# Keys for the maximum moved ahead, constant loads spread over the first chunks, and the last two chunks reordered, in a streaming attention kernel

## The chip, the cores and the metric

The kernel runs on one core of a Trainium2 chip. The metric is the device time of one execution in microseconds; the lower, the better. Beside the time of whole executions there is a profile of one execution, whose times count from the start of its span.

## What is computed

The reference is one block of a network on 128 rows `x` of width 256: cross attention of these rows over a context of 12544 rows, then a small self-attention without softmax, then a layer of 8 experts of which each row takes one. Nearly all of the work is the cross attention, 16 heads of 16 columns:

```python
q = proj(xq, Wq); k = proj(xk, Wk); v = proj(xv, Wv)
dot = scaling * jnp.einsum('bmhf,bnhf->bhmn', q, k)
attn = jax.nn.softmax(dot, axis=-1)
out = jnp.einsum('bhmn,bnhf->bmhf', attn, v)
return jnp.einsum('bmhf,ehf->bme', out, Wo_hf) + bo
...
x = x + _L0_xattn_ref(_layernorm(x, axis=-1), ctx_1024, ctx_1024, ...)
x = x + _L0_attn_ref(_layernorm(x, axis=-1), ...)
x = x + _L0_ffn_ref(_layernorm(x, axis=-1), ...)
```

## The kernel before

**Chunks.** The context is streamed in 49 chunks (`NCH`) of 256 rows. Chunks 0 to 8 are written out (`HEAD`), 32 run in a loop of four per turn, and the last eight (`TAIL`) are written out again. For each chunk SP loads `ctx_f`; ACT and POOL split it into two fp16 halves, `ctx_hi` and `ctx_lo`; PE forms keys into `k_ps` and values into `v_ps` from products of the halves; ACT and DVE split the keys into `k_hi` and `k_lo`; DVE copies the values to `v_st`; and SP writes the keys' halves by three DMAs into `kst`, the stacked keys, whose semaphore PE awaits before a chunk's first scores. Scores go from `kst` and `q_st` to `s_ps` (four groups a chunk, two for each of two banks), ACT turns each group into `weights_f` by Exp, and PE adds weights times values to `o_ps`.

**The order within a chunk `c`** is written by hand in `body` of each engine's pass. PE: score groups 0 and 1 of `c`; the first part of the projections (keys of `c+2` and values of `c+1`, in pairs on two halves of the array); score group 2; the second part; score group 3; then weighted sums 2 and 3 of `c-1`, and 0 and 1 of `c`. The first part starts only when DVE has taken the last keys and values out of PSUM (`k_lo` of `c+1`, `v_st` of `c`). DVE: `v_st` of `c+1`, `k_lo` of `c+2`, then side work. SP: the three stacking DMAs of `c+2` (after `k_hi` and `k_lo`), the context of `c+5`, then side loads. SP's DMAs all go to one queue, in the order of issue.

**Side loads and side work.** `weight_loads` (L336) issues ten loads of what the later layers need, all on the semaphore `rows`: in chunk 0 the rest of `consts`, `wo` (256 KB), `w1` (768 KB), `w2` (256 KB) and `wg`; in chunk 1 `b1_rows` and `b2_t`, which go element by element; in chunk 2 three broadcast biases of 128 KB each. `DOWN_AT` puts a load of 1 MB of expert weights (`m2`) into `stage` in chunks 1, 5, 41 and 45; DVE splits it in two halves two and three chunks later (`dve_experts`). `dve_centring` takes the mean out of six weight rows or tiles, one each in chunks 3 to 8; the first waits for all ten `rows` loads.

**The beginning.** `pe_pass` turns the queries, forms keys of chunk 1 for its first half of columns (`pe_keys(…, 1, 0)`), then the products for the maximum of the first 32 keys (`pe_first_max`, L615), which wait for `q_st` from DVE and ACT, then keys of chunk 1, second half, and values of chunk 0, first half. DVE reduces the products to row maxima; with these in `q_rep` PE turns the queries a second time (L558).

**The end.** In chunk 47 PE has no keys left to form. It does weighted sums 2 and 3 of chunk 46, then score group 0 of chunk 48, weighted sum 0 of 47, score group 1 of 48, weighted sum 1 of 47. ACT may write weights group `i` of chunk 48 once the weighted sum that last read the same buffer is done; `act_weights` awaits a count for that.

In the names that the trace shows, buffer numbers are left out: `w_sb` is `w1_sb` or `w2_sb`, `b_sb` is `b2_sb`, `b_t` is `b2_t`, `b_rows` is `b1_rows`, `m_hi` and `m_lo` are the halves of expert weights.

Of the kernel before, what the change touches and what calls it, by code (L numbers as in the profile page):

```python
# [30 lines left out]
P = 128  # L31
T = 128
D = 256
# [5 lines left out]
NCH = S // CH  # L39
# [6 lines left out]
Q4 = 4  # L46
# [58 lines left out]
def perceiver_kernel(nc, x, ctx_t, wq, wk, wv, wo, bo, w1, b1c, b1v, w2, b2, wg, m1, m2, consts, out):  # L105
    with ExitStack() as ctx:
# [230 lines left out]
        def weight_loads(sp, c):  # L337

            if c == 0:
                sp.dma_start(c_sb[:, EARLY:], consts[:, EARLY:]).then_inc(pro("rows"), 16)  # L340
                for dst, src in ((wo_sb[:, :, 0:D], wo), (w1_sb[:, :, :], w1), (w2_sb[:, :, 0:D], w2), (wg_sb[:, :, :], wg)):
                    sp.dma_start(dst, src).then_inc(pro("rows"), 16)
            if c == 1:
                sp.dma_start(b1_rows[::EW, :], b1c.rearrange("p c -> c p"), allow_slow_non_contiguous=True).then_inc(pro("rows"), 16)
                sp.dma_start(b2_t[:, :], b2.rearrange("o (e p) -> (o p) e", p=P), allow_slow_non_contiguous=True)\  # L345
                  .then_inc(pro("rows"), 16)
            if c == 2:
                for dst, src in ((bo_sb, bo), (b1v_sb, b1v), (b2_sb, b2)):
                    sp.dma_start(dst[:, 0:D], src.to_broadcast([P, D])).then_inc(pro("rows"), 16)

        def expert_load(sp, it):

# [272 lines left out]
        def pe_pass(pe, s, first):  # L625
# [4 lines left out]
            if first:  # L630
                pe.wait_ge(pro("cleared"), CLEARED)
                pe_first_keys(pe)
                pe.wait_ge(pro("q_first"), 1)
                pe_turn_queries(pe, pro, q_first, q_tp_first)
                pe_warm(2)
                pe_keys(pe, s, c, 1, 0)
                pe.wait_ge(pro("q_st_a"), 1)
                pe.wait_ge(pro("q_st_b"), 1)
                pe.wait_ge(pro("kst_first"), 16)
                pe_first_max(pe)  # L640
                pe_keys(pe, s, c, 1, 1)
                pe.wait_ge(pro("wv_lo"), 1)
                pe_values(pe, s, c, 0, 0)
                pe.wait_ge(pro("q_rep"), 2)
            else:
                for k in range(2):
                    for m in range(KT):
                        pe_keys(pe, s, c, k, m)
                pe_values(pe, s, c, 0, 0)
            pe.wait_ge(s("row_max"), 1)  # L650
            pe_turn_queries(pe, s)
            if first:
                pe_clear([0, 1])
            pe_values(pe, s, c, 0, 1)

            def body(c):
# [4 lines left out]
                if c.has(AHEAD):  # L661
                    pe_projections(pe, s, c, 0)
                    pe_scores(pe, s, c, 2)
                    pe_projections(pe, s, c, 1)
                    pe_scores(pe, s, c, 3)
                elif c.has(1):
                    for t in range(KEYT):
                        pe_values(pe, s, c, 1, t)
                    for i in (2, 3):
                        pe_scores(pe, s, c, i)  # L670
                if c.has(-1):
                    for i in (2, 3):
                        pe_weighted(pe, s, Chunk(c.u - 1, c.it), i)
# [1 line left out]
                    for i in (2, 3):  # L675
                        pe_scores(pe, s, c, i)
                for i in (0, 1):
                    if c.it is None and c.u == NCH - 2:
                        pe_scores(pe, s, Chunk(NCH - 1), i)
                    pe_weighted(pe, s, c, i)  # L680
            chunks(pe, body)
            for i in (2, 3):
# [26 lines left out]
        def act_weights(act, s, c, i):  # L709
            act.wait_ge(s("scores"), Q4 * c.n(0) + (i + 1))  # L710
            back = 1 if i < 2 else 2
            if c.has(-back):
                act.wait_ge(s("weighted"), Q4 * c.n(-back) + (i + 1))
            nc.scalar.activation(weights_of(c, i)[:, :], s_ps[i % 2][:, :], ACT.Exp).then_inc(s("weights"), 1)  # L714

# [103 lines left out]
        def dve_pass(dve, s, first):  # L819
# [34 lines left out]
            def body(c):  # L854
                if c.has(1):
                    dve_values(dve, s, c, 1)
                if c.has(AHEAD):
                    dve_keys(dve, s, c, AHEAD)
                if first and c.it is None and 3 <= c.u < HEAD:
                    dve_centring(dve, c.u - 3)  # L860
                if first:
                    dve_experts(dve, c)
            chunks(dve, body)
# [657 lines left out]
```

## Time and profile before

| what | us |
|---|---|
| median of three executions | 329.05 (328.52 to 329.25) |
| the profiled execution | 330.3 |
| its span, first to last instruction | 328.4 |
| PE busy in the span | 313.3 (95%) |
| ACT busy | 247.8 (75%) |
| DVE busy | 149.3 (45%) |

The profiled execution's time is 1.9 us more than its span, and 1.25 us (0.4%) over the median of the three. Chunks are told apart by the start of their first score group on PE: 25.82 us for chunk 2, 34.00, 41.16, 46.66 and 53.31 us for chunks 3 to 6, 264.21 us for one of the last.

### The profile page before, as it was taken

The page shows a single profiled execution, that of the slowest core. Times are in us where ns is not written, and L with a number is a line of the kernel's source. Part 1 is how long each engine was busy: PE and PEld are TensorE (multiplying, and loading weights), DVE is VectorE, ACT ScalarE, POOL GpSimd, SP SyncE. Part 2 cuts the span into 40 slices and gives each one's busy share as a digit, 9 for nine tenths or more (in the row PEclk, how much of TensorE's full clock was granted, in tenths as well). Part 3 has the DMA queues.
Part 4 walks back from the last instruction along what each step waited for, and adds up shares of the span by engine and source line. Part 5 has one row for each costly group of instructions (what it writes and reads, how often), then busy time and mean ns, then how long its engine had stood idle before and what let it go on. Part 6 is the DMA issues. An engine that isn't in the chain of part 4 may idle for free.

```text
span 328.4 us, 16998 instructions
## 1 busy us (share of the span) xinstructions
PE 313.3 (95%) x7412; PEld 264.9 (81%) x7412; DVE 149.3 (45%) x292; ACT 247.8 (75%) x321; POOL 66.6 (20%) x73
## 2 busy tenths in 40 slices
PE   8898889999899999999999999999999999989894
PEld 4687778888798988888888888888888888757462
DVE  7622186572451533634525427244245272634671
ACT  6596687898798989898889898988898988741130
POOL 7421113121121212121212121212121211002000
PEclk9999799999999999999999999999999999999999
DMA  6539745545527346455363373553633733409300
GB/s 184 161 93 288 240 137 192 185 130 189 185 83 262 105 132 236 134 185 178 109 255 112 125 242 125 166 197 118 243 124 117 257 115 96 151 2 365 151 2 23
DMA packets 35706, 52.49 MB, mean 160 GB/s; under 512 B 6740, under 2 KB 26964, under 8 KB 33620
## 3 DMA queue, kind: packets, MB, share of 16 engines
q1 hardware_dynamic: 35380, 51.76, 47.6%
q8 instruction: 28, 0.46, 0.6%
q10 hardware_dynamic: 288, 0.20, 0.2%
q14 instruction: 10, 0.08, 0.1%
HBM read 32.52 MB, written 0.13 MB: 99 GB/s over the span
## 4 chain that ended last, share of the span: by engine, by line
PE 84%; DVE 5%; DMA 3%; SPq 3%; issue 2%; ACT 2%; POOL 1%; DVEq 0%; ACTq 0%; POOLq 0%
PE k_ps L477 34%; PE o_ps L535 25%; PE s_ps L520 13%; DMA b_sb<-in_b 1%; DMA kst<-k_lo 1%; PE v_ps L484 1%; PE o_ps L622 1%; PE v_ps L1438 1%; SPq L324 1%; PE s_ps L1405 1%; ACT weights_f L714 1%; PE k_ps L1426 1%; SPq L345 1%; DVE m_hi L868 1%; PE k_ps L448 0%
## 5 line engine op out<-in xcount | busy, mean ns | idle before, releaser
L714 ACT ACTIVATE weights_f<-s_ps 128x1024 f32<-128x1024 f32 x196 | 196.1, 1028 | 42.0 <-PE s_ps L520 40.8
L772 DVE TENSOR_SCALAR v_st<-v_ps 128x512 f32<-128x512 f32 x49 | 33.9, 691 | 146.2 <-PE v_ps L484 143.2
L407 POOL TENSOR_TENSOR ctx_lo<-ctx_f,ctx_hi 128x512 f16<-128x512 f32 x49 | 57.2, 1166 | 207.9 <-ACT ctx_hi L690 205.9
L535 PE MATMUL o_ps<-weights_f,v_st 128*17 128x128 f32 x3136 | 96.2, 273 | 1.2 <-issue 1.0
L535 PEld LDWEIGHTS o_ps<-weights_f,v_st 128*17 128x17 f32 x3136 | 81.3, 97 | 7.1 <-issue 1.3
L477 PE MATMUL k_ps<-ctx_hi,wk_hi 64*128 64x256 f16 x376 | 72.2, 272 | 1.3 <-DVE k_lo L763 1.0
L520 PE MATMUL s_ps<-q_st,kst 64*128 64x128 f16 x1568 | 69.3, 217 | 3.1 <-DMA kst<-k_lo 3.0
L484 PE MATMUL v_ps<-wv_hi,ctx_hi 64*128 64x256 f16 x376 | 72.3, 272 | 0.0
L484 PE MATMUL v_ps<-wv_lo,ctx_hi 64*128 64x256 f16 x376 | 71.7, 271 | 0.0
L477 PE MATMUL k_ps<-ctx_hi,wk_lo 64*128 64x256 f16 x376 | 71.7, 271 | 0.0
L477 PE MATMUL k_ps<-ctx_lo,wk_hi 64*128 64x256 f16 x376 | 71.6, 271 | 0.0
L484 PE MATMUL v_ps<-wv_hi,ctx_lo 64*128 64x256 f16 x376 | 71.6, 271 | 0.0
L520 PEld LDWEIGHTS s_ps<-q_st,kst 64*128 64x128 f16 x1568 | 52.2, 94 | 17.1 <-issue 8.8
L477 PEld LDWEIGHTS k_ps<-ctx_lo,wk_hi 64*128 64x128 f16 x376 | 35.6, 95 | 4.6
L477 PEld LDWEIGHTS k_ps<-ctx_hi,wk_lo 64*128 64x128 f16 x376 | 35.7, 95 | 4.4
L484 PEld LDWEIGHTS v_ps<-wv_lo,ctx_hi 64*128 64x128 f16 x376 | 35.7, 95 | 0.1
L484 PEld LDWEIGHTS v_ps<-wv_hi,ctx_lo 64*128 64x128 f16 x376 | 35.6, 95 | 0.1
L763 DVE SCALAR_TENSOR_TENSOR k_lo<-k_ps,k_hi 128x512 f16<-128x512 f32 x49 | 33.8, 690 | 1.3
L477 PEld LDWEIGHTS k_ps<-ctx_hi,wk_hi 64*128 64x128 f16 x376 | 30.1, 95 | 4.4 <-issue 1.6
L871 DVE SCALAR_TENSOR_TENSOR m_lo<-stage,m_hi 128x512 f32 (+1 forms) x48 | 31.9, 706 | 2.2
L696 ACT ACTIVATE k_hi<-k_ps 128x512 f16<-128x512 f32 x49 | 29.8, 608 | 3.0 <-PE k_ps L448 1.3
L690 ACT ACTIVATE ctx_hi<-ctx_f 128x512 f16<-128x512 f32 x49 | 30.9, 631 | 0.2 <-DMA ctx_f<-in_ctx_t 0.2
(214 smaller groups left out, 194.6 us busy)
## 6 DMA issues: line engine op xcount, KB each, us to landing
ctx_f<-in_ctx_t SPq DMA_DIRECT2D x49, 256.0 KB, 2.8
kst<-k_hi SPq DMA_DIRECT2D x98, 128.0 KB, 2.1
stage<-in_m SPq DMA_DIRECT2D x12, 1024.0 KB, 5.5
kst<-k_lo SPq DMA_DIRECT2D x49, 128.0 KB, 2.1
m_sb<-in_m SPq DMA_DIRECT2D x4, 1024.0 KB, 7.9
w_sb<-in_w SPq DMA_DIRECT2D x1, 768.0 KB
stage<-in_wk SPq DMA_DIRECT2D x1, 256.0 KB, 2.9
wq_sb<-in_wq SPq DMA_DIRECT2D x2, 128.0 KB, 4.2
```

The costliest lines, as they stand in the source:

```text
L324: eng.dma_start(kst[c.ring(k)][slot::STEP, :, :], src[b][:, :, :]).then_inc(s(f"stack{b}"), 16)
L407: nc.gpsimd.tensor_tensor(ctx_lo[b][:, :, :], ctx_f[c.parity(k)][:, :, :], ctx_hi[b][:, :, :], ALU.subtract).then_inc(s("ctx_lo"), 1)
L477: return nc.tensor.matmul(k_ps3[:, m, :], w[rows, n % KT, m * P:(m + 1) * P], src[bk][rows, n % KT, :], start=(part == 0 and m == 0 and n ...
L484: return nc.tensor.matmul(v_ps3[:, t, :], src[bv][rows, n % KT, t * P:(t + 1) * P], w[rows, n % KT, :], start=(part == 0 and t == 0 and n ...
L520: mm = nc.tensor.matmul(s_ps[half][:, a * 512 + j * T:a * 512 + (j + 1) * T], kst[b][rows, p, key0:key0 + P], q_st[rows, p, :], start=True ...
L535: mm = nc.tensor.matmul(o_ps[half][PR * j:PR * j + VC, col:col + T], v_st[b][:, t, half * HH + h, :], weights_of(c, i)[:, w:w + T], start= ...
L690: nc.scalar.activation(ctx_hi[b][:, :, :], ctx_f[c.parity(k)][:, :, :], ACT.Copy).then_inc(s("ctx_hi"), 1)
L696: nc.scalar.activation(k_hi[c.parity(k)][:, :, :], k_ps3, ACT.Copy, scale=1.0 / GROWN)\
L714: nc.scalar.activation(weights_of(c, i)[:, :], s_ps[i % 2][:, :], ACT.Exp).then_inc(s("weights"), 1)
L763: nc.vector.scalar_tensor_tensor(out=k_lo[b][:, :, :], in0=k_ps3, scalar=1.0 / GROWN, in1=k_hi[b][:, :, :], op0=ALU.mult, op1=ALU.subtract ...
L772: nc.vector.tensor_scalar(v_st[b][:, :, :, 0:HD], v_ps3.rearrange("p t (h d) -> p t h d", h=H), 1.0 / GROWN, None, ALU.mult)\
L871: op = nc.vector.scalar_tensor_tensor(out=lo[:, a, :], in0=stage[:, a, :], scalar=GROWN, in1=hi[:, a, :], op0=ALU.mult, op1=ALU.subtract)
```

## The change

Four edits in one. (1) On PE the products for the maximum go ahead of both halves of the keys of chunk 1, and the first half of the values of chunk 0 goes behind the second turn of the queries and the clearing of `o_ps`. (2) The ten `rows` loads are spread: `consts` and `wo` stay in chunk 0; `w2`, `wg` and the biases are in chunk 2; `b1_rows` and `b2_t` in chunk 3; `w1` in chunk 4. (3) The centring steps go to chunk 5 (two), 6 (two), 7 and 8. (4) In chunk 47 the order on PE becomes weighted sum 2 of 46, weighted sum 0 of 47, score group 0 of 48, weighted sum 3 of 46, score group 1 of 48, weighted sum 1 of 47, and ACT's counts for groups 0 and 3 of chunk 48 are written to match.

```diff
             if c == 0:
                 sp.dma_start(c_sb[:, EARLY:], consts[:, EARLY:]).then_inc(pro("rows"), 16)
-                for dst, src in ((wo_sb[:, :, 0:D], wo), (w1_sb[:, :, :], w1), (w2_sb[:, :, 0:D], w2), (wg_sb[:, :, :], wg)):
-                    sp.dma_start(dst, src).then_inc(pro("rows"), 16)
-            if c == 1:
+                sp.dma_start(wo_sb[:, :, 0:D], wo).then_inc(pro("rows"), 16)
+            if c == 2:
+                sp.dma_start(w2_sb[:, :, 0:D], w2).then_inc(pro("rows"), 16)
+                sp.dma_start(wg_sb[:, :, :], wg).then_inc(pro("rows"), 16)
+                for dst, src in ((bo_sb, bo), (b1v_sb, b1v), (b2_sb, b2)):
+                    sp.dma_start(dst[:, 0:D], src.to_broadcast([P, D])).then_inc(pro("rows"), 16)
+            if c == 3:
                 sp.dma_start(b1_rows[::EW, :], b1c.rearrange("p c -> c p"), allow_slow_non_contiguous=True).then_inc(pro("rows"), 16)
                 sp.dma_start(b2_t[:, :], b2.rearrange("o (e p) -> (o p) e", p=P), allow_slow_non_contiguous=True)\
                   .then_inc(pro("rows"), 16)
-            if c == 2:
-                for dst, src in ((bo_sb, bo), (b1v_sb, b1v), (b2_sb, b2)):
-                    sp.dma_start(dst[:, 0:D], src.to_broadcast([P, D])).then_inc(pro("rows"), 16)
+            if c == 4:
+                sp.dma_start(w1_sb[:, :, :], w1).then_inc(pro("rows"), 16)
...
                 pe_warm(2)
-                pe_keys(pe, s, c, 1, 0)
                 pe.wait_ge(pro("q_st_a"), 1)
                 pe.wait_ge(pro("q_st_b"), 1)
                 pe.wait_ge(pro("kst_first"), 16)
                 pe_first_max(pe)
+                pe_keys(pe, s, c, 1, 0)
                 pe_keys(pe, s, c, 1, 1)
-                pe.wait_ge(pro("wv_lo"), 1)
-                pe_values(pe, s, c, 0, 0)
                 pe.wait_ge(pro("q_rep"), 2)
...
             if first:
                 pe_clear([0, 1])
+                pe.wait_ge(pro("wv_lo"), 1)
+                pe_values(pe, s, c, 0, 0)
             pe_values(pe, s, c, 0, 1)
...
+                if c.it is None and c.u == NCH - 2:
+                    pe_weighted(pe, s, Chunk(c.u - 1), 2)
+                    pe_weighted(pe, s, c, 0)
+                    pe_scores(pe, s, Chunk(NCH - 1), 0)
+                    pe_weighted(pe, s, Chunk(c.u - 1), 3)
+                    pe_scores(pe, s, Chunk(NCH - 1), 1)
+                    pe_weighted(pe, s, c, 1)
+                    return
...
-            if c.has(-back):
+            if c.it is None and c.u == NCH - 1 and i in (0, 3):
+                act.wait_ge(s("weighted"), Q4 * (NCH - 2) + (0, None, None, 1)[i])
+            elif c.has(-back):
                 act.wait_ge(s("weighted"), Q4 * c.n(-back) + (i + 1))
...
-                if first and c.it is None and 3 <= c.u < HEAD:
-                    dve_centring(dve, c.u - 3)
+                if first and c.it is None:
+                    for n in {5: (0, 1), 6: (2, 3), 7: (4,), 8: (5,)}.get(c.u, ()):
+                        dve_centring(dve, n)
```

**SP, from the context load that ends the DMAs of chunk 0 on.** Before:

```order
L319 DMA ctx_f<-in_ctx_t 128x512
L340 DMA c_sb<-in_consts 128x394
L342 DMA wo_sb<-in_wo 128x2x256
L342 DMA w_sb<-in_w 128x1536
L342 DMA w_sb<-in_w 128x2x256
L342 DMA wg_sb<-in_wg 128x16
L324 DMA kst<-k_hi 32x4x512 x2
L324 DMA kst<-k_lo 32x4x512
L319 DMA ctx_f<-in_ctx_t 128x512
L344 DMA b_rows<-in_b1c 4x128x1
L345 DMA b_t<-in_b 128x2x1
L358 DMA stage<-in_m 128x2048
```

After the change:

```order
L319 DMA ctx_f<-in_ctx_t 128x512
L340 DMA c_sb<-in_consts 128x394
L341 DMA wo_sb<-in_wo 128x2x256
L324 DMA kst<-k_hi 32x4x512 x2
L324 DMA kst<-k_lo 32x4x512
L319 DMA ctx_f<-in_ctx_t 128x512
L361 DMA stage<-in_m 128x2048
L324 DMA kst<-k_hi 32x4x512 x2
L324 DMA kst<-k_lo 32x4x512
L319 DMA ctx_f<-in_ctx_t 128x512
L343 DMA w_sb<-in_w 128x2x256
L344 DMA wg_sb<-in_wg 128x16
```

The stacking DMAs of chunk 3 (the first `kst` rows) have 453 KB of side loads ahead of them in place of 1485 KB; the 1 MB for `stage` follows the next context load with nothing between; `w1` (128x1536) stands 20 rows further down, behind the context load of chunk 4.

**PE, from the first turn of the queries to the first score groups.** Before:

```order
L558 MATMUL o_ps<-ident_q,stage 128x128 x8
L566 MATMUL s_ps<-zeros 128x512 x2
L448 MATMUL k_ps<-ctx_hi,wk_hi 128x256 x2
L448 MATMUL k_ps<-ctx_lo,wk_hi 128x256 x2
L448 MATMUL k_ps<-ctx_hi,wk_lo 128x256 x2
L615 MATMUL s_ps<-stage,q_st 128x32 x16
```

After the change:

```order
L561 MATMUL o_ps<-ident_q,stage 128x128 x8
L569 MATMUL s_ps<-zeros 128x512 x2
L618 MATMUL s_ps<-stage,q_st 128x32 x16
L451 MATMUL k_ps<-ctx_hi,wk_hi 128x256 x2
L451 MATMUL k_ps<-ctx_lo,wk_hi 128x256 x2
L451 MATMUL k_ps<-ctx_hi,wk_lo 128x256 x2
```

The sixteen products for the maximum (`s_ps<-stage,q_st`) stand ahead of six key products that they followed.

**DVE, around the first centring step** (`x_bo`, in chunk 3 before, in chunk 5 after). Before:

```order
L763 SCALAR_TENSOR_TENSOR k_lo<-k_ps,k_hi 128x512
L897 TENSOR_TENSOR x_bo<-x_sb,bo_sb 128x256
L900 BN_STATS stats<-x_bo 128x6
L902 BN_AGGR moments<-stats 128x2
L904 TENSOR_SCALAR x_bo<-x_bo,moments 128x256
L905 COPY x_bo<-moments 128x1
L868 TENSOR_SCALAR m_hi<-stage 128x512 x2
L871 SCALAR_TENSOR_TENSOR m_lo<-stage,m_hi 128x512 x2
L772 TENSOR_SCALAR v_st<-v_ps 128x32x16
```

After the change:

```order
L774 SCALAR_TENSOR_TENSOR k_lo<-k_ps,k_hi 128x512
L909 TENSOR_TENSOR x_bo<-x_sb,bo_sb 128x256
L912 BN_STATS stats<-x_bo 128x6
L914 BN_AGGR moments<-stats 128x2
L916 TENSOR_SCALAR x_bo<-x_bo,moments 128x256
L917 COPY x_bo<-moments 128x1
L912 BN_STATS stats<-b_sb 128x6
L914 BN_AGGR moments<-stats 128x2
L916 TENSOR_SCALAR b_sb<-b_sb,moments 128x256
L917 COPY b_sb<-moments 128x1
L919 TENSOR_SCALAR b_t<-b_t,moments 128x2
L783 TENSOR_SCALAR v_st<-v_ps 128x32x16
```

The first step no longer stands ahead of a split of expert weights (`m_hi`, `m_lo`); the second step follows it directly, and the next chunk's `v_st` waits behind both.

## Rows read from the trace of the kernel before

**Rows 1.** The page: PE's busy time, and the granted clock in 40 slices
```profile
PE 313.3 (95%) x7412; PEld 264.9 (81%) x7412; DVE 149.3 (45%) x292; ACT 247.8 (75%) x321; POOL 66.6 (20%) x73
...
PEclk9999799999999999999999999999999999999999
```

**Rows 2.** Windows by chunk: length, busy of PE, PEld, DVE, ACT, POOL; clock, DMA share, GB/s
```profile
25.82:34.00 8.18, 5.57 (x148) 4.89 (x144) 1.39 (x2) 4.77 (x6) 1.16 (x1) 1.00 0.85 250
34.00:41.16 7.16, 7.16 (x145) 5.91 (x146) 1.29 (x2) 4.99 (x6) 1.16 (x1) 0.76 0.88 276
...
46.66:53.31 6.65, 5.68 (x149) 5.07 (x146) 6.55 (x15) 5.00 (x6) 1.33 (x1) 1.00 0.33 109
...
264.21:269.71 5.50, 5.50 (x148) 4.89 (x145) 3.34 (x7) 4.77 (x6) 1.16 (x1) 1.00 0.40 122
```

**Rows 3.** Timeline of PE, chunk 3: start, length, line, operation, wait and releaser
```profile
34.00 0.62 PE L520 MATMUL s_ps<-q_st,kst 64*128 64x128 f16 x16 [2.61 <-DMA kst<-k_lo]
...
34.57 0.42 PE L477 MATMUL k_ps<-ctx_hi,wk_hi 64*128 64x256 f16 x1
```

**Rows 4.** Waits, whole span: who waited for whom, total, times, longest
```profile
PE k_ps L477 <- DVE k_lo L763: 1.0, 1, 1.0
```

**Rows 5.** Timeline of SP's queue: chunks 0 and 1, and the last row in chunk 6
```profile
24.80 1.21 SPq L342 DMA_DIRECT2D w_sb<-in_w  x2
...
26.69 2.21 SPq L324 DMA_DIRECT2D kst<-k_hi  x2
28.94 0.61 SPq L324 DMA_DIRECT2D kst<-k_lo  x1
...
59.91 0.59 SPq L319 DMA_DIRECT2D ctx_f<-in_ctx_t  x1
```

**Rows 6.** DMAs to landing, issued at 28.94, 48.18, 80.97, 280.58, 32.73; last, all twelve
```profile
kst<-k_lo SPq DMA_DIRECT2D x1, 128.0 KB, 5.0
...
kst<-k_lo SPq DMA_DIRECT2D x1, 128.0 KB, 2.0
...
kst<-k_lo SPq DMA_DIRECT2D x1, 128.0 KB, 5.6
...
kst<-k_lo SPq DMA_DIRECT2D x1, 128.0 KB, 4.4
...
stage<-in_m SPq DMA_DIRECT2D x1, 1024.0 KB, 6.8
...
stage<-in_m SPq DMA_DIRECT2D x12, 1024.0 KB, 5.5
```

**Rows 7.** Timeline of DVE: centring in chunks 3 and 4, values and keys in chunk 6
```profile
42.43 0.43 DVE L897 TENSOR_TENSOR x_bo<-x_sb,bo_sb 128x256 f32<-128x256 f32 x1 [1.94 <-DMA b_sb<-in_b]
...
43.91 1.72 DVE L868 TENSOR_SCALAR m_hi<-stage 128x512 f16<-128x512 f32 x2
...
48.07 0.42 DVE L900 BATCH_NORM_STATS2 stats<-b_sb 128x6 f32<-128x256 f32 x1
...
49.20 0.75 DVE L868 TENSOR_SCALAR m_hi<-stage 128x512 f16<-128x512 f32 x2
...
56.86 0.69 DVE L772 TENSOR_SCALAR v_st<-v_ps 128x512 f32<-128x512 f32 x1 [2.54 <-PE v_ps L484]
57.64 0.69 DVE L763 SCALAR_TENSOR_TENSOR k_lo<-k_ps,k_hi 128x512 f16<-128x512 f32 x1
```

**Rows 8.** The beginning: PE and ACT in their timelines, and a piece of the chain
```profile
10.97 0.38 PE L448 MATMUL k_ps<-ctx_hi,wk_hi 128*128 128x256 f16 x2 [0.71 <-DVE k_lo L763]
...
9.86 0.60 ACT L702 ACTIVATE q_st<-o_ps 128x512 f16<-128x512 f16 x1 [0.36 <-PE o_ps L558]
...
11.78 0.30 PE s_ps L615 x16
```

**Rows 9.** The end: PE and ACT in their timelines
```profile
285.07 0.40 PE L520 MATMUL s_ps<-q_st,kst 64*128 64x128 f16 x8 [0.37 <-DMA kst<-k_lo]
...
286.15 3.94 ACT L714 ACTIVATE weights_f<-s_ps 128x1024 f32<-128x1024 f32 x4 [1.08 <-PE o_ps L535]
```

More of the change, by code:

```diff
@@ L677, in body @@
                 for i in (0, 1):
-                    if c.it is None and c.u == NCH - 2:
-                        pe_scores(pe, s, Chunk(NCH - 1), i)
                     pe_weighted(pe, s, c, i)
```

## The prediction

> **What bounds the kernel now.** I read the page first: PE is busy for 313.3 of 328.4 us, and its granted clock is full in all slices but one early one [rows 1]. So time can come only from what PE does not use, and the early slice tells where to look. Next the windows by chunk [rows 2]. A late chunk takes 5.50 us and PE is busy in all of it; the same first-score-to-first-score distance is 8.18 us for chunk 2, 7.16 for chunk 3, 5.50 for chunk 4 (46.66 less 41.16) and 6.65 for chunk 5. Over a plain chunk that is 2.68, 1.66, 0 and 1.15 us: **5.49 us are lost in chunks 2 to 5**, and none of it is work.
>
> Each loss has a cause in the rows. The 2.68: PE sat idle for 2.61 us ahead of the first scores of chunk 3, until the low halves of the stacked keys landed [rows 3]. These were issued at 28.94 and took 5.0 us, where the same transfer with nothing queued ahead takes 2.0 [rows 6]; ahead of it in SP's queue stand the loads of chunk 0, 1485 KB, of which `w1` and `w2` alone held SP for 1.21 us and pushed the high halves to 26.69 [rows 5]. The 1.66: chunk 3 has PE busy throughout, but at a mean clock of 0.76 [rows 2], and its key products take 0.42 us each just after that idle time [rows 3]: that is the lower level, 1.2 GHz, granted after a wait and then taken back. The 1.15: PE waited 1.0 us once for `k_lo` [rows 4]. DVE wrote that one late, because the centring of chunk 3 had waited for the biases until 42.43 [rows 7], and the expert splits of chunks 3 and 4 then ran with the centring in between; in chunk 5 DVE is busy for 6.55 of 6.65 us [rows 2].
>
> **The change part by part.** All times ahead are estimates from the rows, counted in the profiled execution.
>
> *The beginning.* The chain holds 0.30 us of PE for the sixteen products for the maximum, and PE idles 0.71 us just before the keys of chunk 1, for `k_lo` [rows 8]. The products need `q_st`, of which ACT's half is done at 9.86 + 0.60 = 10.46. Put ahead of the keys they run from about 10.5 to 10.8, inside that idle time, and the keys still start at 10.97. The values that now follow the turn are the same products on the same engine, so they move nothing. Gain 0.30; the bounds are 0 (the products don't fit) and 0.71 (all of the idle time). I take 0.30, the row itself. All chunks start 0.30 earlier: chunk 2 at 25.52, chunk 3 at 31.02, chunk 4 at 36.52, chunk 5 at 42.02, chunk 6 at 47.52 and chunk 7 at 53.02, if each takes 5.50.
>
> *The loads ahead of chunk 3's keys.* The SP queue keeps 453 KB there instead of 1485. SP comes to the high halves where it came to `w1`, at 24.80 − 0.30 = 24.5 (`k_hi` is ready by then), and to the low ones two issues of some 0.6 us later, at about 25.7 instead of 28.94. Even with the old 5.0 us they land at 30.7, before 31.02; with 2.0 at 27.7. The wait of 2.61 goes, and with it the lower clock of chunk 3. Gain 2.68 + 1.66 = 4.34.
>
> *The loads that take their place.* The 1 MB for `stage` now stands right between the keys of chunk 3 and those of chunk 4. In chunk 6 `k_lo` ends at 58.33, 5.02 us after the chunk's start [rows 7]; so chunk 4's low halves are issued at about 25.52 + 5.02 + 0.06 = 30.6 and are needed at 36.52, 5.9 us later. The slowest row of this transfer, behind a 1 MB load, has 5.6 [rows 6]. Cost 0, with 0.3 us to spare; the bounds are 0 and, if it misses by 1 us and the clock falls too, 1.0 + 1.66 = 2.66. `w2`, `wg` and the biases in chunk 2, and the element-by-element loads in chunk 3, have a megabyte or less between one set of keys and the next, so this bound covers them too.
>
> *DVE.* Without the centring in chunks 3 and 4, the splits there have their data (the 1 MB is issued at some 27 us, lands by 34 at 6.8 us [rows 6], and is wanted at 36) and the late `k_lo` goes: gain 1.15. In its place DVE waits in chunk 5 for `w1`, the last of the ten loads. SP is through with the context load of a chunk at 59.91 + 0.59 − 53.31 = 7.19 us after its start [rows 5], so `w1` is issued at 43.7. A load of 1024 KB takes 5.5 us in the median of twelve and 6.8 behind other loads [rows 6]; `w1` has three quarters of the bytes. Between 0.75 × 5.5 = 4.1 and 6.8 us it lands at 47.8 to 50.5. DVE comes to the centring at 42.02 + 5.02 = 47.0. The two steps take 1.48 and 1.13 us [rows 7], 2.6 together; behind them are `v_st` and `k_lo`, 1.47 us from 56.86 to 58.33, and PE wants that `k_lo` with the projections of chunk 7, 0.45 us after its start, at 53.5. So nothing is late if `w1` lands by 53.5 − 1.5 − 2.6 = 49.4. I take 5.5 us whole, the nearest row for a queue that is no longer backed up: 49.2, cost 0, just inside; bounds 0 and 1.1. Chunk 6's two steps (2.3 us) fit between `k_lo` and the next values, 4.0 us later; chunks 7 and 8 keep what they had.
>
> Here a rule of the Trainium skill speaks against the change: *DMA: Bandwidth & Descriptors*, "Rules for kernel authors", advises to issue a DMA early, compute, and wait on its semaphore late. `w1` now has 3.3 us from issue to wait, where it had some 17. By that rule the new wait shows in the time; by the rows, issuing early is what cost 4.34 us here, since one queue carries the keys as well. The rule is weighed as the second rival.
>
> *The end.* PE waited 0.37 us for the keys of chunk 48, and ACT 1.08 us for weighted sum 0 of chunk 47 to free its buffer [rows 9]. With that sum ahead, ACT starts about 0.7 earlier, but it then waits for weighted sum 1 of 47, and score group 2 of chunk 48 comes after the same amount of PE work behind the same landing (4.4 us after its issue [rows 6]). ACT's last two groups therefore start when they did. Gain 0; bounds −0.1 (an order that helps the first group and delays the second) and 0.37 (the keys land before PE asks).
>
> **Sum.** 0.30 + 4.34 + 1.15 + 0 = 5.79 us. Against the profiled execution's 330.3 that is 324.5. That execution is 1.25 us over the median of three, 329.05; taken off the median, the forecast is 323.3. If all of the 1.25 lay in these waits, the gain would be 4.5 and the time 324.5.
>
> **The rivals.**
> *Keys of chunk 4 come late* behind the 1 MB load. For: 5.6 us of 5.9 are used in one row. Against: SP's queue is emptier than when that row was taken. 0.2 to 2.66 us lost: 323.5 to 326.0. Chance 0.12.
> *DVE waits for `w1`.* For: 3.3 us between issue and wait, and a deadline 0.2 us behind the middle estimate. Against: the queue ahead holds only one context and one set of keys. 0.1 to 1.1 us lost: 323.4 to 324.4. Chance 0.20.
> *The change does not do what it says*: the 5.0 us belongs to the keys' transfer itself, and chunk 3 is late with fewer loads too. Then 4.34 stays lost and 1.45 is gained: 327.6. Against: the row of 2.0, and 30.7 before 31.02. Chance 0.05.
> *Slower*: the same wait for `w1` in chunk 5, but long. PE idles for as long as `w1` lands after 49.4, and from an idle time like the 2.61 on it also loses 1.66 to the clock. It decides at 5.79 + 0.66 − 1.66 = 4.8 us of idle time: `w1` landing at 54.2, 10.5 us after its issue, gives 329.7, and each us more another one. For: the loads of four-byte elements go just ahead. Against: these stood ahead of the load of 6.8 us as well. Chance 0.05.
>
> **How the numbers follow.** The forecast of 323.3 has the remaining 0.58. About 0.2% (0.66 us) is what a measurement of this kernel can tell from no change. The range goes from 322.3 (0.37 at the end, and 0.66 of measurement) to 326.0 (the worst of the first rival); it leaves out the last two rivals. Faster 0.93: forecast, first two rivals and most of the third. Within 0.2% 0.03: 0.02 of the third, where less is gained than counted, and 0.01 of the fourth. Slower 0.04: the rest of the fourth.
>
> **What would show it.** Right: no wait of PE for `kst` ahead of chunk 3; full clock in the fifth slice; first scores 5.5 us apart from chunk 2 to chunk 7; the products for the maximum before 10.97; the same spacing of ACT's last two groups. DVE's wait in chunk 5 should be there and be 1 to 3 us long, with no wait of PE behind it. Wrong: a wait of PE for `kst` at chunk 4 or for `k_lo` at chunk 7, or a stretch at the lower clock after 25 us.

## The result and the profile after

The changed kernel takes 325.04 us in the median of four runs (323.84 to 326.35), the kernel before 329.10 in four runs beside it (328.52 to 329.25). The ratio is 0.9881, 95% interval 0.9839 to 0.9922: faster by 4.06 us, or 1.2%. The forecast was 323.3 in a range of 322.3 to 326.0: the direction and the range held, and 1.7 us of the forecast gain are missing. The profiled execution took 324.7, with a span of 322.9, where before it took 330.3, with 328.4. In this document a median is taken over all executions of a kernel, while a ratio leaves out the few that were over 1.5% slower than its fastest.

The page of the changed kernel, PE's busy time and the granted clock in 40 slices:

```profile
PE 311.3 (96%) x7412; PEld 263.9 (82%) x7412; DVE 148.6 (46%) x292; ACT 247.5 (77%) x321; POOL 66.6 (21%) x73
...
PEclk9999999999999999999999999999999999999999
```

The dip in the fifth slice [rows 1] is gone, and PE is busy for 2 us less with as many instructions. The windows of the changed kernel for chunks 2 to 7, each from its first scores to the next chunk's (length; busy of PE, PEld, DVE, ACT, POOL; clock, DMA share, GB/s):

```profile
25.42:31.02 5.60, 5.60 (x149) 4.99 (x146) 1.39 (x2) 4.77 (x6) 1.16 (x1) 1.00 0.97 310
31.02:36.52 5.50, 5.50 (x146) 4.89 (x144) 1.86 (x4) 4.77 (x6) 1.16 (x1) 1.00 0.78 239
36.52:42.03 5.51, 5.51 (x148) 4.90 (x145) 3.35 (x7) 4.77 (x6) 1.17 (x1) 1.00 0.72 173
42.03:47.54 5.51, 5.51 (x149) 4.90 (x146) 2.86 (x5) 4.77 (x6) 1.16 (x1) 1.00 0.68 217
47.54:53.04 5.50, 5.50 (x148) 4.89 (x144) 2.35 (x9) 4.77 (x6) 1.45 (x1) 1.00 0.92 341
53.04:59.66 6.62, 5.69 (x150) 5.08 (x146) 6.10 (x18) 4.99 (x6) 1.16 (x1) 1.00 0.40 127
```

Read beside [rows 2], this is most of the gain. Chunks 2 to 5 took 27.49 us (25.82 to 53.31) and take 22.12; of the 5.49 us lost there, 0.1 is left. Chunk 7 is the new one: it takes 6.62, of which PE is busy for 5.69, and DVE for 6.10. That is the picture of chunk 5 before, two chunks later. The chain of waits says what it waited for (start, length, what):

```profile
44.35 6.13 DMA w_sb<-in_w
50.49 0.02 issue
50.51 0.44 DVE x_bo L909
...
53.31 0.59 DVE v_st L783
53.90 0.61 DVE k_lo L774
54.51 0.09 issue
54.60 0.27 PE k_ps L480
```

The timeline of DVE has the same wait from the waiting side:

```profile
46.36 0.69 DVE L774 SCALAR_TENSOR_TENSOR k_lo<-k_ps,k_hi 128x512 f16<-128x512 f32 x1
50.51 0.43 DVE L909 TENSOR_TENSOR x_bo<-x_sb,bo_sb 128x256 f32<-128x256 f32 x1 [3.46 <-DMA w_sb<-in_w]
...
53.22 0.68 DVE L783 TENSOR_SCALAR v_st<-v_ps 128x512 f32<-128x512 f32 x1
53.82 0.68 DVE L774 SCALAR_TENSOR_TENSOR k_lo<-k_ps,k_hi 128x512 f16<-128x512 f32 x1
```

`w1` was issued at 44.35, took 6.13 us and landed at 50.48; DVE had come to the centring at 46.36 + 0.69 = 47.05. The prediction's deadline was 49.4. So `k_lo` came 1.1 us late, and PE stood idle for 0.93 us. The same piece seen from PE, with the beginning (idle time and releaser in brackets):

```profile
10.57 0.37 PE L618 MATMUL s_ps<-stage,q_st 64*128 64x32 f16 x16 [0.30 <-DVE q_st L716]
10.98 0.38 PE L451 MATMUL k_ps<-ctx_hi,wk_hi 128*128 128x256 f16 x2
...
14.57 0.62 PE L523 MATMUL s_ps<-q_st,kst 64*128 64x128 f16 x16
...
54.60 0.27 PE L480 MATMUL k_ps<-ctx_hi,wk_hi 64*128 64x256 f16 x1 [0.93 <-DVE k_lo L774]
```

The products for the maximum fill the idle time ahead of the keys, which start at 10.98 as before (10.97, [rows 8]); the first scores of chunk 0 then come at 14.57, before at 14.96.

In the two profiled executions the span fell by 5.5 us: 0.40 up to the start of chunk 2 (25.82 to 25.42), 4.34 in chunks 2 to 7 (38.58 to 34.24; chunk 8 started at 64.40 and starts at 59.66), and 0.8 behind them. Of the last, 0.32 lie at the end, from the first weights of chunk 47 to the last of chunk 48 (8.92 to 8.60), and 0.26 in chunk 11, where PE stands idle in both kernels for a cause that the profile calls "issue" (0.98 us before, 0.74 after): it waits for nothing that the profile shows. The last section says why such a wait is read here as one for PE's own instructions.

### The profile page after: what moved, and what is told of

It is laid out like the page before. It is cut to its first block, busy times and chain, and to the rows that moved or that the text cites. A ratio compares the mean times of both kernels' runs of the same rounds, so it can differ in the third digit from the quotient of the medians.

```text
span 322.9 us, 16998 instructions
## 1 busy us (share of the span) xinstructions
PE 311.3 (96%) x7412; PEld 263.9 (82%) x7412; DVE 148.6 (46%) x292; ACT 247.5 (77%) x321; POOL 66.6 (21%) x73
## 4 chain that ended last, share of the span: by engine, by line
PE 83%; SPq 5%; DVE 4%; DMA 3%; ACT 2%; issue 2%; POOL 0%; DVEq 0%; ACTq 0%; POOLq 0%
PE k_ps L480 33%; PE o_ps L538 24%; PE s_ps L523 13%; SPq L324 2%; DMA w_sb<-in_w 2%; DMA kst<-k_lo 1%; PE o_ps L625 1%; PE v_ps L487 1%; PE v_ps L1450 1%; ACT weights_f L725 1%; PE s_ps L1417 1%; PE k_ps L1438 1%; ACT k_hi L705 1%; SPq L319 1%; SPq L349 0%
## 5 line engine op out<-in xcount | busy, mean ns | idle before, releaser
L883 DVE SCALAR_TENSOR_TENSOR m_lo<-stage,m_hi 128x512 f32 (+1 forms) x48 | 31.0, 689 | 2.2
L705 ACT ACTIVATE k_hi<-k_ps 128x512 f16<-128x512 f32 x49 | 29.8, 608 | 2.0 <-PE k_ps L451 0.9
```

Of the source, the lines that this page charges most:

```text
L705: nc.scalar.activation(k_hi[c.parity(k)][:, :, :], k_ps3, ACT.Copy, scale=1.0 / GROWN)\
L883: op = nc.vector.scalar_tensor_tensor(out=lo[:, a, :], in0=stage[:, a, :], scalar=GROWN, in1=hi[:, a, :], op0=ALU.mult, op1=ALU.subtract)
```

## The experiments

Theory A is the prediction's own: the time lost early came from side loads ahead of the stacked keys on one queue and from the centring ahead of `k_lo`; the changed kernel gives part of it back in a wait for `w1`. The rivals: another of the four edits carries the gain; the wait for `w1` is covered or only moves when it is taken away; the loads' position hardly matters.

### Which edit carries the gain

Two kernels are the kernel before with one edit alone. The first has only the order at the beginning:

```diff
                 pe_warm(2)
-                pe_keys(pe, s, c, 1, 0)
                 pe.wait_ge(pro("q_st_a"), 1)
...
                 pe_first_max(pe)
+                pe_keys(pe, s, c, 1, 0)
                 pe_keys(pe, s, c, 1, 1)
...
```

> Kernel before, with the new order of PE at the beginning alone. Theory: chunk 0's first scores start 0.39 us earlier (14.57 instead of 14.96), but the loads of chunk 0 are issued only as much earlier, so the wait ahead of chunk 3 is not shortened: 0.4 us under before, 328.7. Rival: nothing is gained (329.1), because the keys of chunk 3 land when they did and the wait takes the 0.4 us up.

Measured: 328.91 beside 329.24, ratio 0.9998 (0.9957 to 1.0038). The second has only the order of the last chunks:

```diff
+                if c.it is None and c.u == NCH - 2:
+                    pe_weighted(pe, s, Chunk(c.u - 1), 2)
+                    pe_weighted(pe, s, c, 0)
+                    pe_scores(pe, s, Chunk(NCH - 1), 0)
...
```

> Kernel before, with the new order of chunks 47 and 48 alone. Theory: 0 (329.1): ACT's last two groups start when they did, and the 0.33 us that the end gained in the profiled execution came from the keys of chunk 48, which landed 4.10 us after their issue and not 4.44. Rival: the order itself gains 0.3 to 0.4 us (328.7), at a landing of 4.4 us too.

Measured: 329.20 beside 329.24, ratio 0.9997 (0.9967 to 1.0027). The third is the kernel before with the loads spread and the centring late, and the old order at both ends:

> Kernel before, with the spread loads and the later centring steps alone (no edit of PE's order at the beginning or the end). Theory: these two carry nearly all of the gain: 2.68 + 1.66 + 1.15 less the new 1.11 = 4.4 us under before in the profiled execution, 3.7 in the timed ones if the beginning is worth 0.4 of the 4.1 measured: 325.4. Rival: the timed executions of before lose less in chunks 2 to 5 than the profiled one (which is 1.25 us over the median), so this gives 3 us or less and the rest is from the beginning and the end.

Measured: 325.46, ratio 0.9867 (0.9812 to 0.9922). So the loads and the centring carry all of the gain that the timing can see, and the two orders none; an effect of 0.4 us would lie inside these intervals.

The profile of the order at the beginning alone shows where its 0.4 us can go. PE in its timeline:

```profile
10.31 0.37 PE L615 MATMUL s_ps<-stage,q_st 64*128 64x32 f16 x16 [0.30 <-DVE q_st L707]
...
32.74 0.65 PE L535 MATMUL o_ps<-weights_f,v_st 128*17 128x128 f32 x9 [2.44 <-issue]
```

And its windows for chunks 2 and 3 (here and in the experiments below, a window starts at the second part of a chunk's work, the first projections, some 0.44 us behind its first scores):

```profile
25.61:34.66 9.05, 6.61 (x150) 5.50 (x144) 1.38 (x2) 4.77 (x7) 1.16 (x1) 0.90 0.89 265
34.66:41.06 6.40, 6.40 (x152) 5.40 (x150) 1.29 (x2) 4.99 (x6) 1.16 (x1) 0.87 0.74 250
```

The beginning is earlier, but chunk 2 takes 9.05 (8.84 from first scores to first scores): the wait in it takes the lead up. And the wait of 2.44 us is not for `kst`: it is "issue" again. In the profile of the order at the end alone, the old loads show a third face (waits of PE from 20 to 60 us):

```profile
PE k_ps L477 <- DVE k_lo L771: 2.7, 1, 2.7
PE s_ps L520 <- DMA kst<-k_lo: 2.0, 2, 1.4
```

With the old loads, PE thus lost 5.5 us in chunks 2 to 5 in the profile before, 4.9 and 5.4 in these two, each time behind another wait.

What all profiles share is when the keys of chunk 3 land. PE wants them 5.5 us after its first scores of chunk 2. In the five profiles with the old loads (before, and the kernels with the beginning, the end, the centring or the filler alone) their low halves land 7.3 to 8.3 us after these scores; in the six with the loads spread, 3.7 to 5.1. So with the old loads the keys are late every time, also where another wait, ending later, hides it.

### The centring alone

The kernel before with the third edit alone: the loads stay, the centring goes to chunks 5 to 8.

```diff
-                if first and c.it is None and 3 <= c.u < HEAD:
-                    dve_centring(dve, c.u - 3)
+                if first and c.it is None:
+                    for n in {5: (0, 1), 6: (2, 3), 7: (4,), 8: (5,)}.get(c.u, ()):
+                        dve_centring(dve, n)
```

> Kernel before, with the centring steps alone moved to chunks 5 to 8 (the loads stay where they are). Theory: what makes k_lo late in chunk 5 is the first centring step's wait for the biases ahead of the expert split; without it chunk 5 takes 5.5 us and not 6.65, the wait ahead of chunk 3 stays, and the time is 1.1 us under before. Rival: the split itself waits for its load of 1 MB as long, k_lo is late all the same, and nothing is gained.

Measured: 327.55 beside 329.37, ratio 0.9967 (0.9923 to 1.0011): the interval holds 1, so the time by itself settles nothing. The windows of chunks 2, 3 and 5 do:

```profile
25.87:34.24 8.37, 5.58 (x152) 4.89 (x148) 1.39 (x2) 4.78 (x7) 1.16 (x1) 1.00 0.91 242
34.24:39.86 5.62, 5.57 (x152) 4.89 (x147) 2.39 (x5) 4.77 (x6) 1.16 (x1) 1.00 0.94 325
45.37:50.88 5.51, 5.51 (x152) 4.90 (x148) 3.31 (x7) 4.78 (x7) 1.16 (x1) 1.00 0.42 123
```

Chunk 5 is back at 5.51, so the 1.15 us were the centring's, as the prediction had it. The wait for the keys of chunk 3 stays, as it should with the old loads. But chunk 3 ran at the full clock here, although PE had been idle for longer than the 2.61 us of [rows 3]:

```profile
33.80 0.62 PE L520 MATMUL s_ps<-q_st,kst 64*128 64x128 f16 x16 [2.79 <-DMA kst<-k_lo]
```

So the 1.66 us of lower clock in the prediction's sum is a price that not every execution pays. The interval of this kernel and that of the loads with the centring (0.9812 to 0.9922) only just do not overlap: the loads add to the centring, but how much each is worth is not fixed by the times.

### The clock apart from the wait

The kernel before with eleven products of zeros put ahead of the scores of chunk 3, so that PE is not idle while the keys land:

```diff
                 final = c.it is None and c.u == NCH - 1
+                if first and c.it is None and c.u == 3:
+                    pe.wait_ge(s("weights"), Q4 * c.n(0) - 1)
+                    pe_warm(11)
                 if not final:
```

> Kernel before, with eleven products of zeros into the first score bank put ahead of the scores of chunk 3, so that PE works while it waits for the stacked keys; their results are overwritten. Theory: the lower clock of chunk 3 is the price of PE's idle time; with PE busy the granted clock stays 1.00 after 25 us, chunk 3 takes 5.5 us and not 7.16, the keys still land when they land, and the time falls by 1 to 1.66 us, to some 327.8. Rival: the clock falls all the same (zeros don't count, or the cause is another), and the time is that of before or longer by what of the 2.35 us of added products lies outside the wait.

Measured: 331.01 beside 328.94, ratio 1.0073 (1.0033 to 1.0113): slower. The windows of chunks 2 and 3:

```profile
25.98:35.88 9.90, 8.22 (x162) 6.00 (x159) 1.38 (x2) 4.77 (x6) 1.17 (x1) 1.00 0.76 211
35.88:41.39 5.51, 5.51 (x152) 4.90 (x148) 1.38 (x2) 4.78 (x7) 1.17 (x1) 1.00 0.94 304
```

And PE in between:

```profile
32.19 0.84 PE L535 MATMUL o_ps<-weights_f,v_st 128*17 128x128 f32 x20 [1.52 <-issue]
33.19 2.11 PE L566 MATMUL s_ps<-zeros 128*128 128x512 bf16 x9 [0.16 <-issue]
```

The clock stayed full and chunk 3 took 5.51, but the filler did not lie where the wait lies: PE had already waited 1.52 us at "issue", the low halves (issued at 27.09, 5.8 us to landing) were there at 32.9, and the 2.3 us of products came on top. Covering such a wait with work fails when the wait moves from one execution to the next. Whether PE's idle time is what brings the lower level, this kernel does not show.

### The wait for `w1`

Four kernels move `w1` or its wait. The first is the changed kernel with a semaphore of its own for `w1`, which PE waits for ahead of the first product that uses it; the centring, which reads the other nine loads only, no longer does:

```diff
-        ROW_DMAS = 10
+        ROW_DMAS = 9
...
             if c == 4:
-                sp.dma_start(w1_sb[:, :, :], w1).then_inc(pro("rows"), 16)
+                sp.dma_start(w1_sb[:, :, :], w1).then_inc(pro("w1"), 16)
...
+                pe.wait_ge(pro("w1"), 16)
                 pe.wait_ge(ln1("xn_t"), 1)
```

> The changed kernel with one edit: the load of w1 has a semaphore of its own, which PE awaits just ahead of the first product that reads w1 (after all chunks); DVE's first centring step waits for the other nine loads. Theory: DVE's wait of 3.46 us for w1 in chunk 5 is what makes k_lo late and leaves PE idle 0.93 us in chunk 7; without it that wait goes, chunk 6 takes 5.50 us instead of 6.62, and the time falls by about 1.1 us under the changed kernel's 325.04, to 323.9, and its spread of 2.5 us shrinks if the landing of w1 is what varies. Rival: the wait only moves (the biases land as late, or the two centring steps and the splits alone fill DVE); then the time stays at 325.0 and PE still waits for k_lo once.

(The chunk called 6 there, and again where `w1` comes in chunk 5, is the one of 6.62 us, chunk 7 by its first scores.)

Measured: 325.13 beside 329.24, ratio 0.9877 (0.9826 to 0.9929): no better than the changed kernel. DVE's wait is gone, but chunk 7 takes 6.61 all the same. Its window:

```profile
53.20:59.81 6.61, 5.57 (x152) 4.89 (x147) 4.32 (x15) 4.77 (x7) 1.16 (x1) 1.00 0.50 161
```

The timeline of PE at its end:

```profile
59.37 0.34 PE L523 MATMUL s_ps<-q_st,kst 64*128 64x128 f16 x6 [1.04 <-DMA kst<-k_lo]
```

And those low halves from issue to landing (issued at 52.8; KB, us):

```profile
kst<-k_lo SPq DMA_DIRECT2D x1, 128.0 KB, 6.5
```

The keys of chunk 8 now come late, with 6.5 us where the same transfer has 2.0 with nothing queued ahead [rows 6]. They run beside the 1 MB for `stage` that was issued at 48.59, itself behind `w1`, and landed 8.1 us later, at about 56.7. In the changed kernel DVE's wait has them issued only at 54.53, when that load is nearly through, and they land after 2.1. So one wait hid the other: this is the first rival's mechanism, four chunks later than the prediction put it. The second kernel takes `w1` out of that place as well, into chunk 7:

```diff
-            if c == 4:
+            if c == 7:
                 sp.dma_start(w1_sb[:, :, :], w1).then_inc(pro("w1"), 16)
```

> The changed kernel with w1 on a semaphore of its own (as in the first experiment) and loaded in chunk 7, behind both expert loads of the first chunks. Theory: in the profiled execution of the first experiment DVE's wait went, but the keys of chunk 8, behind w1 and 1 MB for stage in the same queue, landed 6.5 us after their issue and PE idled 1.04 us; with w1 out of chunk 4 that queue is 768 KB shorter, all chunks from 2 to 8 take 5.5 to 5.6 us, and the time is 1 us under the changed kernel's of the same call, some 324.0. Rival: 1 MB ahead of the keys is enough by itself (or w1 in chunk 7 meets the expert load of chunk 9), a wait of PE for kst stays somewhere in chunks 4 to 11, and the time is that of the changed kernel.

The changed kernel itself was run again beside it:

> The changed kernel as it is, for more times of it beside the other runs of this call and a second profiled execution. Theory: 325 us, as before; the wait of DVE for w1 in chunk 5 is there again (w1 lands 5.5 to 6.8 us after its issue), and PE idles in chunk 7 for as long as w1 lands after 49.4 us. Rival: that wait was an accident of one execution; then all chunks from 2 to 7 take 5.5 us and the profiled span is near 321.8.

Measured: 323.53 with `w1` in chunk 7, ratio 0.9857 (0.9801 to 0.9913), and 325.38 for the changed kernel, ratio 0.9893 (0.9838 to 0.9949), both beside 328.94. PE's waits for others from 12 to 280 us with `w1` in chunk 7:

```profile
PE k_ps L480 <- DVE v_st L783: 0.3, 1, 0.3
```

Its windows of chunks 6 and 7:

```profile
47.47:52.97 5.50, 5.50 (x152) 4.89 (x147) 3.81 (x14) 4.77 (x6) 1.16 (x1) 1.00 0.77 282
52.97:58.48 5.51, 5.51 (x152) 4.90 (x148) 3.25 (x13) 4.77 (x6) 1.16 (x1) 1.00 0.46 154
```

The changed kernel, in its second profile, again waits for `w1` (timeline of DVE):

```profile
49.94 0.43 DVE L909 TENSOR_TENSOR x_bo<-x_sb,bo_sb 128x256 f32<-128x256 f32 x1 [3.17 <-DMA w_sb<-in_w]
```

The kernel with the loads and the centring alone has its loads in the same places as the changed kernel. In its profile DVE waits 1.96 us for `w1`, chunk 7 starts only at 54.28, and PE never waits for `k_lo`; yet chunks 2 to 7 lose 2.5 us. Its waits of PE from 24 to 62 us:

```profile
PE v_ps L487 <- issue: 1.5, 2, 0.9
```

So the price of the loads' new places, too, shows up behind different waits.

With `w1` in chunk 7 nothing is late from chunk 2 to chunk 47 in this profile, and it has the lowest median of the kernels that load everything. Its lead over the changed kernel is 1.85 us of medians, but the two intervals overlap: it is not shown by the times. Its profile is that of its fastest execution (321.77). It spares 0.8 to 1.1 us in chunk 7, but also the wait in chunk 11, which an edit of `w1` need not have removed: in the two kernels under "The end", with `w1` in chunk 7 as well, chunks 2 to 8 take 5.5 to 5.7 us each again, and the wait in chunk 11 is back with 1.82 and 1.00 us.

The third kernel is the changed one with `w1` back in chunk 0, ahead of the keys of chunk 3, and nothing else moved:

```diff
                 sp.dma_start(wo_sb[:, :, 0:D], wo).then_inc(pro("rows"), 16)
+                sp.dma_start(w1_sb[:, :, :], w1).then_inc(pro("rows"), 16)
...
-            if c == 4:
-                sp.dma_start(w1_sb[:, :, :], w1).then_inc(pro("rows"), 16)
```

> The changed kernel with the load of w1 alone put back to chunk 0, behind wo; all else as changed. Theory: the backlog in the one queue, not a single load, makes the keys of chunk 3 late: 1221 KB stand ahead of them instead of 453 (1485 before), so PE waits for kst (or for its own instructions) by 1 to 2.6 us ahead of chunk 3, with or without the lower clock behind, and DVE no longer waits in chunk 5: 326 to 328.5 us. Rival: w1 is not what mattered (the biases in chunk 2 or the element-by-element loads in chunk 1 were); then chunk 3 starts on time, DVE does not wait, and the time is 1 us under the changed kernel.

Measured: 325.21, ratio 0.9881 (0.982 to 0.9943), as fast as the changed kernel, which was not expected. The mechanism was: its windows of chunks 2 and 3 are

```profile
25.68:33.74 8.06, 5.89 (x152) 4.99 (x147) 1.38 (x2) 4.77 (x6) 1.16 (x1) 1.00 1.00 346
33.74:39.43 5.69, 5.69 (x152) 5.00 (x148) 2.46 (x5) 4.77 (x7) 1.16 (x1) 1.00 0.77 204
```

One load of 768 KB is enough to bring chunk 2 from 5.60 to 8.06 with the DMA share at 1.00. Here, too, PE waited at "issue" first:

```profile
32.53 0.41 PE L537 MATMUL o_ps<-weights_f,v_st 128*17 128x128 f32 x8 [2.17 <-issue]
```

Behind that wait the keys were late as well: their low halves were issued at 25.11, took 7.6 us and landed at 32.7, where PE wanted them at 30.7. The clock stayed full, and no centring waits for `w1`; so it lost 2.7 us in chunks 2 and 3 and nothing in chunk 7. The changed kernel's second profile lost 0.8 in chunk 7 and 1.27 in a wait at "issue" in chunk 11, which this one does not show. That nearly evens them out in these two profiles; whether it does so in most executions stays open. By the times, then, the place of `w1` alone decides nothing, though it is three quarters of what was taken from the head of the queue; what the other loads that were moved (`w2`, the biases, the element-by-element ones) are worth was not run by itself.

The fourth kernel puts `w1` a chunk later than the change does, in chunk 5, under the old common semaphore:

```diff
-            if c == 4:
+            if c == 5:
                 sp.dma_start(w1_sb[:, :, :], w1).then_inc(pro("rows"), 16)
```

> The changed kernel with w1 loaded one chunk later, in chunk 5, while DVE still waits for it in chunk 5: the suspected wait, about doubled. Theory (deadline 49.4 us in the count of the prediction): w1 is issued 5.5 us later and lands 5.5 to 6.8 us after that, at 54.7 to 56; PE then idles 5 to 6.5 us for k_lo in chunk 7 and pays for a lower clock on top (1.66 in chunk 3 of the kernel before), so chunk 6 takes 10.5 to 13.5 us instead of 6.3 to 6.6, and the time is 4 to 7 us over the changed kernel: 329 to 332. Rival: PE has more slack than counted (v_st and k_lo of that chunk are not wanted so early) and only 1 or 2 us are lost.

Measured: 333.75 beside 329.37, ratio 1.0117 (1.0030 to 1.0203): slower than before, and 8.7 us over the changed kernel, where 4 to 7 were expected. PE in its timeline:

```profile
60.22 0.37 PE L480 MATMUL k_ps<-ctx_hi,wk_hi 64*128 64x256 f16 x1 [6.14 <-DVE k_lo L774]
...
60.38 0.41 PE L480 MATMUL k_ps<-ctx_hi,wk_hi 64*128 64x256 f16 x1
```

The window of its chunk 7:

```profile
53.89:68.14 14.25, 8.11 (x152) 6.84 (x148) 8.69 (x27) 4.99 (x6) 1.16 (x1) 0.76 0.32 110
```

This is the prediction's slower rival, made to happen: DVE waits 7.98 us for `w1`, PE 6.14 for `k_lo`, and products of 0.41 us follow, the lower level. The chunk loses 14.25 − 5.50 = 8.75, of which at most 8.75 − 6.14 = 2.61 is the clock, where the rival counted 1.66.

### The end

To see whether the order of the last chunks can help when the keys are early, two kernels have `w1` in chunk 7 and only a quarter of the last 1 MB load (the other three quarters are left out), one with the new order and one with the old:

```diff
+            if i == 3:
+                sp.dma_start(stage[:, 0, :], m2[i][:, 0:2, :]).then_inc(pro("experts"), 16)
+                return
             sp.dma_start(stage[:, :, :], m2[i]).then_inc(pro("experts"), 16)
```

> The kernel of the fifth experiment with a quarter of the last 1 MB load only (chunk 45; the rest of that expert's weights are stale), so that the keys of chunk 48 land sooner; new order of chunks 47 and 48. In all executions seen, old order and new, the end of the weights comes 4.5 us after the landing of these keys. Theory: with the keys landed before PE asks for them the order is free to matter; the same PE work stands ahead of score group 2 in both, so from the first weights of chunk 47 to the last of chunk 48 it takes 8.2 to 8.4 us in this run and the next alike. Rival: the new order is 0.3 us or more shorter.

> As the run before it, with the old order of chunks 47 and 48. Theory: 8.2 to 8.4 us from the first weights of chunk 47 to the last of chunk 48, as with the new order. Rival: 0.3 us or more longer than the new order. In both runs chunks 2 to 8 should take 5.5 us each, as in the fifth experiment, if that was no accident.

One execution of each: 324.06 us with the new order, 323.25 with the old. The low halves of chunk 48 landed after 2.1 us in both. (In the profiles where they take 4.1 to 4.4, the end of the weights comes 5.1 us behind their landing, not 4.5.) ACT's last groups with the new order:

```profile
275.76 4.83 ACT L728 ACTIVATE weights_f<-s_ps 128x1024 f32<-128x1024 f32 x5 [0.92 <-PE s_ps L526]
281.06 3.06 ACT L728 ACTIVATE weights_f<-s_ps 128x1024 f32<-128x1024 f32 x3 [0.47 <-PE o_ps L541]
```

And with the old:

```profile
275.00 3.91 ACT L720 ACTIVATE weights_f<-s_ps 128x1024 f32<-128x1024 f32 x4 [0.92 <-PE s_ps L526]
279.41 3.95 ACT L720 ACTIVATE weights_f<-s_ps 128x1024 f32<-128x1024 f32 x4 [0.50 <-PE o_ps L541]
```

From the first weights of chunk 47 to the end of the last it is 284.12 − 275.76 = 8.36 and 283.36 − 275.00 = 8.36. The new order only moves the wait: ACT does five groups and then three, in place of four and four.

## Why the prediction was right or wrong

*The beginning*: 0.30 was forecast and 0.40 is in the trace, by the way described. Alone it cannot be measured, since the wait in chunk 2 takes it up.

*The loads ahead of chunk 3's keys*: right. The low halves were issued at 25.30 (25.7 forecast), took 5.2 us (5.0 as the worst taken) and landed at 30.5, ahead of 31.02. In this profile the transfer itself was no faster, as the third rival had it; what took the wait away is its issue 3.6 us sooner. In the other five profiles with the loads spread it took 3.8 to 4.7, so the rival does not hold. Chunks 2 and 3 went from 15.34 to 11.10, 4.24 where 4.34 was counted. What the prediction did not see is that this loss has more than one face: with the old loads PE waited at "issue" or for `k_lo` in some profiles and for the keys in others, and the lower clock followed in two of the four without filler only.

*The loads that take their place*: right for chunk 4. Its low halves were issued at 30.97 (30.6 forecast), landed at 34.9 and were needed at 36.52; they took 3.9 us where 5.6 was allowed for.

*The centring away from chunks 3 and 4*: right; 1.14 in the profile against 1.15, and it is the centring alone that gives it.

*DVE's wait for `w1`*: **this is the step that failed**. "I take 5.5 us whole, the nearest row for a queue that is no longer backed up: 49.2, cost 0, just inside." `w1` was issued 0.65 us later than forecast, took 6.13 and landed at 50.48; chunk 7 lost 1.12 (0.82 in the second profile), which is the upper bound given for it, 1.1. The second rival happened, and so did its sign, a wait of PE for `k_lo` at chunk 7; DVE's wait was 3.46 us where 1 to 3 were to be seen. The deadline itself, 49.4, was good: the landing missed it by 1.1, 0.65 from the issue and 0.63 from the transfer less the 0.2 in hand, and the chunk grew by just that. The mistake was to put a middle value that stood 0.2 us ahead of a deadline down as a cost of nothing: of the bracket for the landing, 47.8 to 50.5, 1.1 us lay past the deadline, and an issue 0.65 late moved all of it.

By the rule of the Trainium skill weighed there (*DMA: Bandwidth & Descriptors*, "Rules for kernel authors": issue early, wait late), the new wait was to show, and the trace agrees, with 1.12 us and with 8.75 where `w1` comes a chunk later still. Issuing early, on the queue that also carries the keys, costs more in the profiles: 2.7 us in chunks 2 and 3 with `w1` back in chunk 0, though the time was that of the changed kernel. What met both, in one profile, was to load `w1` in chunk 7 and let the wait go late as well, to the engine that uses it.

*The end*: nothing was forecast and nothing seen is due to the order. The 0.32 in the profiled pair goes with the landing of the last keys, 4.1 us after issue against 4.4 [rows 6]: in the changed kernel's second profile, with 4.4, the same stretch takes 8.92 us, as before.

*The sum*: in the profiled pair it was 5.79 forecast and 5.5 measured, since the 1.12 lost in chunk 7 is in part made up by 0.8 that was not forecast: that the two come so close is luck. In the medians it was 4.06. The second error is thus in carrying the sum over: the forecast took 5.79 off the median of 329.05, though the profiled execution was 1.25 over it, and named 324.5 as the time if those 1.25 lay in the waits counted. Other profiles of the old loads lost 4.2 (the centring alone, 3.0, with chunk 5's 1.15 put back), 4.9 and 5.4 us in chunks 2 to 5, so the 5.49 was the highest of four and part of the 1.25 may lie there; and a profile with the new loads lost 2.5 in chunks 2 to 7. How the 1.25 split stays open. The 0.2% that the prediction allowed for a measurement was also too little: the intervals here are 0.3 to 0.9% to either side.

*The slower rival*: its mechanism and its direction are real, as the kernel with `w1` in chunk 5 shows; the change stops a chunk short of it.

## What to carry to other kernels

Where one queue carries side loads and small transfers that the main engine waits for, put the loads where the next small transfer has slack, and then see what waits for the loads: a common semaphore makes each reader wait for the last of them. A load with no reader for a long time belongs late, with a wait of its own at the engine that uses it. A landing time estimated within a few tenths of its deadline should be counted as a likely miss, and a wait read from one profile should be looked for in another before its whole price is counted.

## What the runs showed of the hardware that was not expected

PE can stand idle at "issue" while the DMA engines are full, and the packets of instructions point to why. The transfers from 28.5 to 32.6 us of the kernel with `w1` back in chunk 0, ahead of its wait of 2.17 us (queue, kind: packets, MB, share of 16 engines; a packet counts whole where it starts, so the shares can exceed 100%):

```profile
q1 hardware_dynamic: 706, 1.65, 102.3%
q8 instruction: 1, 0.02, 1.5%
```

The profile counts the packet of instructions (queue q8) among those of the same 16 engines as the data; it takes some 1.0 us. Waits of this kind stood near 32.5 us in three kernels with loads ahead of chunk 3's keys (2.44, 2.17 and 1.52 us). In these three a packet starts at 29.8 to 30.2 us, after none for 8 to 10 us; in eight others, in which PE did not wait so there, a packet starts between 26.2 and 28.3. In chunk 11 the wait is there in most profiles, before and after (0.98 and 0.74), and again behind a gap: packets start at 75.0 and 83.6 before, at 70.5 and 78.5 after. In thirteen such waits PE went on 2.3 to 2.6 us after the start of a packet. That is why they are read here as waits for instructions. Why a packet comes late is not shown: that it stands behind the data fits the first three, but no run moved the packet alone.

The lower clock level came after idle times of PE of 2.61, 2.44 and 6.14 us, and not after 2.79, 2.71 and 2.17. It lasted longest, and cost up to 2.61 us in place of 1.66, after the longest. So in these profiles the length of an idle time alone does not tell whether the clock falls.
